# A two-layer image kernel: when the next image's rows are loaded and made, and where two inverse transforms stand

## The chip, the cores and the metric

The kernel runs on one core of a Trainium2 chip. Its time is device microseconds of one execution; the median of 3 runs of the kernel before is 3536.44 us (3534.05 to 3537.01). TensorE is PE, VectorE DVE, ScalarE ACT, GpSimd POOL; SyncE (SP) issues the DMAs.

## The reference

Two layers on x of shape (16, 32, 256, 256), in float32; each is x + layer(groupnorm(x)).

```python
def _gn(v, G=16, eps=1e-5):            # groups of two channels, over all rows and columns
    ...
    return ((g - m) / jnp.sqrt(s + eps)).reshape(v.shape)

# layer 0, of the normalised x
dh = x[:, :, 1:, :] - x[:, :, :-1, :]  # last row zero; dw alike along columns
diff_out = jnp.einsum('bchw,oc->bohw', jnp.concatenate([x, dh, dw], axis=1), conv_w) + conv_b
xf = jnp.fft.rfft2(x)                  # 2 x 32 x 32 low modes, each mixed over channels by its own matrix
fno_out = jnp.fft.irfft2(out_ft, s=(H, W))
# layer 1
out = jax.lax.conv_general_dilated(x, weight, (1, 1), [(1, 1), (1, 1)], ...) + bias   # 3 x 3

x = x + layer0(_gn(x))
x = x + layer1(_gn(x))
```

## The kernel before

Three phases follow each other: `spectra` (statistics of x and its forward transforms), `mixing` (the matrices of the modes), and `images`, which begins at about 1025 us and which alone is changed. It takes the 16 images one by one, and the engines work at two layers of neighbouring images.

An image is cut into NC = 16 chunks of 16 rows; partitions are 4 rows by 32 channels. Two chunks make a pair m, the unit of loads and stores (1 MB, in four DMAs of 256 KB). Pairs 0 and 1 (chunks 0 to 3, EC = 4) live in `xe`, which has two buffers by the parity of the image. Pairs 2 to 7 live in `x1`, of which there is one: pair m of the next image can be loaded only when pair m of this image has been stored. Layer 0's result, and then layer 1's, is added into the same place.

A chunk goes through a chain in each layer a:

- ACT, `produce(a, b, k)`: normalises chunk k of image b into `hn` (L908 and L910 in layer 0, L914 in layer 1) and rounds it to float16 in `win` (L917). `win` and `mid` hold RING = 4 chunks, so chunk k waits until PE is done with chunk k - 4.
- POOL, `low`: the remainder, in float16 too (L873).
- DVE, `skew`: copies both, moved by a row, into `mid` (L1000, two or three copies).
- PE, `layer0` or `layer1`: two steps p to a chunk, into a pair of PSUM banks. There are NP = 3 such pairs, and each use waits for the third last to be freed (the semaphore `freed`, counted by `unit`). A step of layer 0 also transforms the modes in `gi` along the columns (L1121).
- DVE, `evacuate`: adds PSUM into `x1` or `xe` (L985) and frees the banks; in layer 0 `row_statistics` (L992) follow.

`invert(b, i)`, four (IP) for an image, transforms the mixed modes `gm` of image b + 2 along the rows while layer 1 of image b runs: PE (L1172), ACT (L924) and DVE (L971), through one use of a PSUM pair. `INV` names the chunks of layer 1 behind which they stand: 2, 5, 8 and 11.

All is written out by hand. `body(b, ...)` of each engine starts at chunk 3 of layer 0, PE and DVE; after chunk 15 PE makes chunks 0, 1 and 2 of layer 0 of the next image while the statistics of layer 0's result go from DVE (L1009, L1011) over PE (`mean`, L1179, two) and ACT (the root, L942) back to DVE. Then follow the 16 chunks of layer 1. ACT makes chunks 0 to 3 of the next image before the root, and chunks 4 to 6 between layer 1's chunks 12 to 15. `turns` calls the bodies: two written out, a loop of six turns of two images, and the last two.

SP (`load`, `store`, `load_modes`) works in order: a wait of one DMA holds all behind it. It stores pair m when layer 1's chunk 2m + 1 is out of PSUM. Its load of pair m of the next image comes behind store m + 1; the `xe` loads of image b + 2 come behind stores 1 and 2. `below0` is a small DMA for the last row of layer 0.

Of the kernel before, what the change touches and what calls it, by code (L numbers as in the profile page):

```python
# [59 lines left out]
NC = H // (J * GC)  # L60
# [6 lines left out]
EC = 4  # L67
INV = (2, 5, 8, 11)

# [598 lines left out]
def images(nc, x, cw, cb, w3, b3, t_inv_h, t_inv_w, mats, gmax, stat_d, modes_d, out):  # L668
    with ExitStack() as ctx:
# [112 lines left out]
        def made(a, b, k):  # L782

            if a == 1:
                c = 16 + k if is_(b, B - 1) else 20 + k + max(0, k - 12)
            elif k >= EC + RING - 1 or is_(b, 0):
                c = k
            else:
                c = k - 16 if k < EC else 2 * k - 7
            return 32 * b + c, c % 2  # L790
# [24 lines left out]
        def _(sp):  # L815
# [4 lines left out]
            def load(b, par, m):  # L820

                if m < 2:
                    wait(sp, xe_in[m], 64 * b)
                    step_over()
                    wait(sp, o_st[m], 64 * (4 * (b - 2) + 1))
                else:
                    wait(sp, x_in[m % 2], 64 * (3 * b + (m - 2) // 2))
                    step_over()
                    wait(sp, o_st[m % 2], 64 * (4 * (b - 1) + m // 2 + 1))
                start_load(sp, b, par, m)  # L830

            def store(b, par, m):
                sp.wait_ge(freed, unit(1, b, 2 * m + 1)[0] + 1)
                step_over()
                for r in range(J):
                    sp.dma_start(rows(out, b, m)[r], place(par, 2 * m, 2, slice(32 * r, 32 * r + 32))
                                 ).then_inc(o_st[m % 2], 16)

            def body(b, par, more, inverts):

                load(b, par, NC // 2 - 1)
                if inverts:
                    sp.wait_ge(inv_ps, IP * (b + 2))
                    load_modes(sp, b + 2)
                sp.wait_ge(skewed[0], NC * b + NC)

                sp.dma_start(mid[0][0:32, :, 0:1, :], win[0][96:128, :, GR - 1:GR, :]).then_inc(below0, 16)
                for m in range(NC // 2):
                    store(b, par, m)
                    if inverts and m in (1, 2):  # L850
                        load(b + 2, par, m - 1)
                    if more and m > 2:
                        load(b + 1, 1 - par, m - 1)

            load(0, 0, 2)
            load(0, 0, 3)
            sp.wait_ge(inv_ps, IP)
            load_modes(sp, 1)
            for m in range(4, 7):
                load(0, 0, m)  # L860
            for m in range(2):
                load(1, 1, m)
            turns(sp, body)
# [4 lines left out]
        def _(pool):  # L868
# [8 lines left out]
            def body(b, par, more, inverts):  # L877
# [5 lines left out]
                for k in range(NC):  # L883
                    low(1, b, k)
                    if more and 12 <= k < 15:
                        low(0, b + 1, k - 8)

# [5 lines left out]
        def _(act):  # L893
# [40 lines left out]
            def body(b, par, more, inverts):  # L934
# [9 lines left out]
                for k in range(NC):  # L944
                    produce(1, b, k, par)
                    if inverts and k - 3 in INV:
                        invert(b + 2, INV.index(k - 3), par)
                    if more and 12 <= k < 15:
                        produce(0, b + 1, k - 8, 1 - par)

# [14 lines left out]
        def _(dve):  # L965
# [72 lines left out]
            def body(b, par, more, inverts):  # L1038
                for k in range(EC - 1, NC):
# [4 lines left out]
                    elif more and k < NC - 1:  # L1044
                        skew(0, b + 1, k + RING - 1 - NC)
                    if inverts and k == 2 * EC:
                        constant_mode(b + 2)
# [8 lines left out]
                for k in range(RING - 1):  # L1056
                    if more and k + 1 < EC - 1:
                        evacuate(0, b + 1, k + 1, 1 - par)
                    skew(1, b, k)
                for k in range(NC):  # L1060
                    evacuate(1, b, k, par)
# [29 lines left out]
        def _(pe):  # L1091
# [90 lines left out]
            def body(b, par, more, inverts):  # L1182
                for p in range(2 * EC - 2, 2 * NC):
                    layer0(b, p, par)
                for p in range(2 * EC - 2 if more else 0):
                    layer0(b + 1, p, 1 - par)
                    if p in (1, 2):
                        mean(b, p - 1)
                if not more:
                    for i in range(2):  # L1190
                        mean(b, i)
                for p in range(2 * NC):
                    layer1(b, p)
# [173 lines left out]
```

## Time and profile before

| | us |
|---|---|
| median of 3 runs | 3536.44 |
| profiled execution | 3537.35 |
| its span | 3535.5 |
| busy: PE / DVE / ACT / POOL | 2824.3 / 2897.7 / 2132.8 / 1652.0 |
| mean granted clock of PE | 0.877 of 2.4 GHz |

The span runs from the first to the last instruction of one execution; busy times are shares of it in which an engine works, and they are averages over phases with different limits. A timeline has one row for an instruction, or for several that follow each other, with its start, its length and the idle time before it with what ended it. A window's row gives each engine's busy time in it; clock 1.00 is 2.4 GHz and 0.50 is 1.2 GHz.

### The profile page before, as it was taken

To read this page: it belongs to the slowest core of one execution; us is meant where nothing else is said; L and a number is where in the kernel's file an instruction comes from. 1 tells how busy PE (TensorE), PEld (TensorE's weight loads), DVE (VectorE), ACT (ScalarE), POOL (GpSimd) and SP (SyncE) were. 2 spreads that over 40 slices of the span, in tenths; PEclk is the share of its full clock that TensorE was granted. 3 is DMA by queue.
4 is the path that set the end of the run, shared out by engine and by line. 5 is a ranking of instruction groups with operands and counts; after the bars stand their busy time and mean duration, and the time that the engine had idled before them with its cause. 6 is when DMAs were issued, how large, how long until landed. Compare 5 with 4: busy or idle time off the path is not lost.

```text
span 3535.5 us, 100423 instructions
## 1 busy us (share of the span) xinstructions
PE 2824.3 (80%) x40520; PEld 1775.0 (50%) x40520; DVE 2897.7 (82%) x5744; ACT 2132.8 (60%) x2593; POOL 1652.0 (47%) x648
## 2 busy tenths in 40 slices
PE   3767767743338999898898999889889989899897
PEld 3766666642213545545454554545455454545545
DVE  7999999945459788988889798887979888888875
ACT  5888888858726555555455555545555554555544
POOL 4777777730044444444444444434444443444533
PEclk9777677775569999999999999999999999999998
DMA  6666666636571728355372826436282644628154
GB/s 197 203 201 203 197 199 200 208 62 129 119 128 29 161 51 186 71 129 119 81 168 44 187 66 134 112 89 151 61 187 52 148 109 92 137 63 192 42 128 97
DMA packets 491724, 453.34 MB, mean 128 GB/s; under 512 B 45141, under 2 KB 488917, under 8 KB 491222
## 3 DMA queue, kind: packets, MB, share of 16 engines
q1 hardware_dynamic: 491222, 446.36, 52.8%
q8 instruction: 349, 5.72, 0.7%
q14 instruction: 153, 1.25, 0.1%
HBM read 294.73 MB, written 142.61 MB: 124 GB/s over the span
## 4 chain that ended last, share of the span: by engine, by line
issue 30%; POOL 23%; PE 8%; DVE 7%; ACT 1%; DMA 1%; SPq 0%; POOLq 0%; ACTq 0%; DVEq 0%
POOL im_win L873 23%; PE ps L1156 5%; DVE im_mid L1000 3%; DVE im_x L985 1%; DVE im_bs L992 1%; PE ps L1137 1%; PE ps L1129 1%; PE ps L1121 1%; DMA im_x<-in_x_dram 1%; PE ps L1172 0%; DVE im_gi L971 0%; ACT im_win L917 0%; DVE im_xe L985 0%; POOLq L872 0%; ACT im_hn L914 0%
## 5 line engine op out<-in xcount | busy, mean ns | idle before, releaser
L873 POOL TENSOR_TENSOR im_win<-im_hn,im_win 128x1024 f16<-128x1024 f32 (+1 forms) x512 | 1101.6, 2154 | 1405.5 <-ACT im_win L917 1396.9
L1156 PE MATMUL ps<-im_mid,im_lw 128*32 128x512 f16 x9792 | 1092.6, 382 | 175.1 <-DVE im_mid L1000 140.3
L1000 DVE COPY im_mid<-im_win 64x2080 f16<-64x2080 f16 (+2 forms) x1152 | 935.9, 822 | 195.9 <-POOL im_win L873 187.8
L1156 PE MATMUL ps<-im_win,im_lw 128*32 128x512 f16 x9216 | 1085.3, 396 | 0.0
L1156 PEld LDWEIGHTS ps<-im_mid,im_lw 128*32 128x32 f16 x9792 | 667.5, 99 | 585.6 <-DVE im_mid L1000 170.4
L258 POOL TENSOR_TENSOR sp_lo<-sp_xt,sp_hi 128x2048 f16<-128x2048 f32 x128 | 522.1, 4079 | 225.6 <-DVE sp_hi L411 187.6
L917 ACT CAST im_win<-im_hn 128x1024 f16<-128x1024 f32 (+1 forms) x512 | 536.9, 1049 | 16.2
L908 ACT ACTIVATE im_hn<-im_x,im_scc 128x1024 f32<-128x1024 f32 x192 | 238.7, 1243 | 500.3 <-PE ps L1137 360.1
L985 DVE SCALAR_TENSOR_TENSOR im_x<-ps,im_q,im_x 128x1024 f32<-128x1024 f32 x384 | 492.7, 1283 | 54.7 <-PE ps L1156 43.5
L1156 PEld LDWEIGHTS ps<-im_win,im_lw 128*32 128x32 f16 x9216 | 467.2, 100 | 3.3
L1137 PE MATMUL ps<-im_win,im_lw 128*64 128x512 f16 x1536 | 436.8, 393 | 9.1 <-DVE im_mid L1000 9.1
L1137 PE MATMUL ps<-im_mid,im_lw 128*64 128x512 f16 (+1 forms) x1728 | 439.1, 368 | 2.3 <-issue 2.3
L1129 PE MATMUL ps<-im_win,im_lwr 128*128 128x512 f16 x1536 | 430.1, 390 | 0.2 <-POOL im_win L873 0.2
L914 ACT ACTIVATE im_hn<-im_x,im_sc 128x1024 f32<-128x1024 f32 x192 | 238.5, 1242 | 197.8 <-PE ps L1156 195.6
L339 DVE BATCH_NORM_STATS2 sp_st<-sp_xt 128x6 f32<-128x512 f32 x512 | 335.6, 678 | 9.3 <-DMA sp_xt<-in_x_dram 9.3
L1121 PE MATMUL ps<-im_iw,im_gi 128*128 128x256 f16 x2048 | 321.3, 281 | 25.5 <-issue 19.4
L474 PE MATMUL ps_y<-sp_th,sp_hi 128*128 128x66 f16 x4096 | 300.5, 220 | 21.5 <-issue 12.6
L474 PEld LDWEIGHTS ps_y<-sp_th,sp_hi 128*128 128x128 f16 x4096 | 302.1, 123 | 22.9 <-issue 13.3
L277 ACT ACTIVATE sp_xt<-sp_xt,sp_sn 128x1024 f32<-128x1024 f32 x256 | 305.1, 1254 | 0.0
L474 PE MATMUL ps_y<-sp_th,sp_lo 128*128 128x66 f16 x2048 | 293.1, 221 | 0.1
L1121 PEld LDWEIGHTS ps<-im_iw,im_gi 128*128 128x128 f16 x2048 | 165.1, 101 | 228.8 <-issue 158.4
L1137 PEld LDWEIGHTS ps<-im_win,im_lw 128*64 128x64 f16 x1536 | 127.8, 109 | 283.4 <-issue 217.1
(128 smaller groups left out, 3663.5 us busy)
## 6 DMA issues: line engine op xcount, KB each, us to landing
sp_xt<-in_x_dram SPq DMA_DIRECT2D x128, 1024.0 KB, 5.9
im_x<-in_x_dram SPq DMA_DIRECT2D x384, 256.0 KB, 5.2
out_dram<-im_x SPq DMA_DIRECT2D x384, 256.0 KB, 4.5
im_xe<-in_x_dram SPq DMA_DIRECT2D x128, 256.0 KB, 5.3
out_dram<-im_xe SPq DMA_DIRECT2D x128, 256.0 KB, 3.9
modes<-sp_xi SPq DMA_DIRECT2D x256, 32.0 KB, 4.2
modes_scratch<-mx_g SPq DMA_DIRECT2D x16, 512.0 KB, 8.4
im_gm<-modes_scratch SPq DMA_DIRECT2D x32, 256.0 KB, 6.4
```

The lines of the kernel that those rows point to most:

```text
L258: nc.gpsimd.tensor_tensor(lo[q % 2][:], xt[q][:], hi[q % NHI][:], ALU.subtract).then_inc(lo_out, 1)
L277: last = nc.scalar.activation(v, v, ACT.Identity, bias=sn[:, 1, q, g:g + 1], scale=sn[:, 0, q, g:g + 1])
L339: ins = nc.vector.bn_stats(st[:, c, :], xt[q][:, c].rearrange("p a w -> p (a w)"))
L474: last = nc.tensor.matmul(o, part[:, c, hh, wh * P:(wh + 1) * P], th[:, hl, hh, :], start=(k == 0), stop=(k == 5))
L873: nc.gpsimd.tensor_tensor(win[a][:, 1, g0:g0 + GC, X0:X0 + W + 1 - a], hn[h][:, :, 0:W + 1 - a], win[a][:, 0, g0:g0 + GC, X0:X0 + W + 1 - ...
L917: nc.scalar.copy(win[a][:, 0, g0:g0 + GC, X0:X0 + wd], hn[h][:, :, 0:wd]).then_inc(hi_out, 1)
L985: nc.vector.scalar_tensor_tensor(out=at, in0=ps[:, bank:bank + 2, :].rearrange("p a w -> p (a w)"), scalar=q[:, a:a + 1], in1=at, op0=ALU. ...
L1000: last = nc.vector.tensor_copy(to, of)
L1121: nc.tensor.matmul(ps[:, bank, W * i:W * (i + 1)], gi[par][:, r:r + J, :].rearrange("p h o -> p (h o)"), iw[:, hl, :], start=(i == hl == 0 ...
L1129: nc.tensor.matmul(ps[:, bank, W * at:W * (at + count)], lwr[:, wl].rearrange("p m o -> p (m o)"), rhs, start=False, stop=False, skip_grou ...
L1137: last = nc.tensor.matmul(ps[64 * half:64 * half + 64, bank, W * at:W * (at + count)], lw0[:, wl, half].rearrange("p m o -> p (m o)"), rhs ...
L1156: last = nc.tensor.matmul(ps[32 * j:32 * j + 32, bank, W * at:W * (at + count)], lw1[:, wl, j, dx, :], rhs, start=(dx == wl == xl == at == 0),
```

## The change

1. SP: load m (2 to 5) of the next image comes right behind store m. Load 6 stands at the start of the next body, ahead of the modes; load 7 behind the modes. `pace(b, k)` waits until k chunks of layer 0 are out of PE: load 7 for 5, the `xe` loads (now of image b + 1) for 8 and 11. The `xe` loads no longer wait for a store.
2. ACT and POOL make chunks 4 to 6 of the next image after layer 1's chunk 15; `made` counts accordingly.
3. `INV = (-1, -1, 4, 9)`: PE does inverses 0 and 1 behind the next image's chunk 2, ahead of layer 1's chunk 0, inverses 2 and 3 behind chunks 4 and 9. ACT takes them behind its chunks 1, 2, 7 and 12 of layer 1, DVE the first two behind its copies of chunks 1 and 2. The constant is added to the modes at chunk 14 (it was 8).
4. PE: both means stand behind the first chunk of the next image; the second stood a step later.

```diff
-INV = (2, 5, 8, 11)
+INV = (-1, -1, 4, 9)
+INV_HI = (1, 2, 7, 12)
...
             if a == 1:
-                c = 16 + k if is_(b, B - 1) else 20 + k + max(0, k - 12)
-            elif k >= EC + RING - 1 or is_(b, 0):
-                c = k
+                c = 16 + k if is_(b, B - 1) else 20 + k
             else:
-                c = k - 16 if k < EC else 2 * k - 7
+                c = k - 16 if k < EC and not is_(b, 0) else k
...
                 if m < 2:
+
                     wait(sp, xe_in[m], 64 * b)
                     step_over()
-                    wait(sp, o_st[m], 64 * (4 * (b - 2) + 1))
...
+            def pace(b, k):
+                sp.wait_ge(conv[0], 2 * NC * b + 2 * k)
+                step_over()
+
             def body(b, par, more, inverts):
 
-                load(b, par, NC // 2 - 1)
+                load(b, par, 6)
                 if inverts:
                     sp.wait_ge(inv_ps, IP * (b + 2))
                     load_modes(sp, b + 2)
+                pace(b, 5)
+                load(b, par, 7)
+                for m in range(2 if more else 0):
+                    pace(b, 8 + 3 * m)
+                    load(b + 1, 1 - par, m)
                 sp.wait_ge(skewed[0], NC * b + NC)
...
                 for m in range(NC // 2):
                     store(b, par, m)
-                    if inverts and m in (1, 2):
-                        load(b + 2, par, m - 1)
-                    if more and m > 2:
-                        load(b + 1, 1 - par, m - 1)
...
+                    if more and 2 <= m < 6:
+                        load(b + 1, 1 - par, m)
...
                 for k in range(NC):
                     produce(1, b, k, par)
-                    if inverts and k - 3 in INV:
-                        invert(b + 2, INV.index(k - 3), par)
-                    if more and 12 <= k < 15:
-                        produce(0, b + 1, k - 8, 1 - par)
+                    if inverts and k in INV_HI:
+                        invert(b + 2, INV_HI.index(k), par)
+                if more:
+                    for k in range(EC, EC + RING - 1):
+                        produce(0, b + 1, k, 1 - par)
...
                     skew(1, b, k)
+                    if inverts and k:
+                        invert(b + 2, k - 1, par)
...
-                    if p in (1, 2):
-                        mean(b, p - 1)
+                    if p == 1:
+                        mean(b, 0)
+                        mean(b, 1)
...
+                if inverts:
+                    invert(b + 2, 0)
+                    invert(b + 2, 1)
                 for p in range(2 * NC):
                     layer1(b, p)
```

How the instructions stand. SP in the first body, from the store of pair 1 on; `out_dram<-im_xe` and `out_dram<-im_x` are stores, `im_xe` and `im_x` loads, `im_o_st` counts stores landed. Before:

```order
L836 DMA out_dram<-im_xe 32x8x256 [waits im_ps_freed]
L836 DMA out_dram<-im_xe 32x8x256 x3
L723 DMA im_xe<-in_x_dram 32x8x256 [waits im_xe_in0,im_o_st0]
L723 DMA im_xe<-in_x_dram 32x8x256 x3
L836 DMA out_dram<-im_x 32x8x256 [waits im_ps_freed]
L836 DMA out_dram<-im_x 32x8x256 x3
L723 DMA im_xe<-in_x_dram 32x8x256 [waits im_xe_in1,im_o_st1]
L723 DMA im_xe<-in_x_dram 32x8x256 x3
L836 DMA out_dram<-im_x 32x8x256 [waits im_ps_freed]
L836 DMA out_dram<-im_x 32x8x256 x3
```

Now, the same place:

```order
L835 DMA out_dram<-im_xe 32x8x256 [waits im_ps_freed]
L835 DMA out_dram<-im_xe 32x8x256 x3
L835 DMA out_dram<-im_x 32x8x256 [waits im_ps_freed]
L835 DMA out_dram<-im_x 32x8x256 x3
L724 DMA im_x<-in_x_dram 32x8x256 [waits im_x1_in0,im_o_st0]
L724 DMA im_x<-in_x_dram 32x8x256 x3
L835 DMA out_dram<-im_x 32x8x256 [waits im_ps_freed]
L835 DMA out_dram<-im_x 32x8x256 x3
L724 DMA im_x<-in_x_dram 32x8x256 [waits im_x1_in1,im_o_st1]
L724 DMA im_x<-in_x_dram 32x8x256 x3
```

Each load of `im_x` waits for the store two rows above it, where before another pair's store lay between, and no `im_xe` load stands here. Those stand in layer 0, ahead of the small DMA into `im_mid` (SP, same body, now):

```order
L724 DMA im_x<-in_x_dram 32x8x256 [waits im_conv0,im_x1_in1]
L724 DMA im_x<-in_x_dram 32x8x256 x3
L724 DMA im_xe<-in_x_dram 32x8x256 [waits im_conv0,im_xe_in0]
L724 DMA im_xe<-in_x_dram 32x8x256 x3
L724 DMA im_xe<-in_x_dram 32x8x256 [waits im_conv0,im_xe_in1]
L724 DMA im_xe<-in_x_dram 32x8x256 x3
L855 DMA im_mid<-im_win 32x2x260 [waits im_skewed0]
```

They wait for `im_conv0`, PE's count of layer 0's steps.

DVE in the first body, from the edge of `mid` before layer 1 on; L985 (now L991) empties PSUM, L1000 (now L1006) copies rows, L971 (now L977) is an inverse's part. Before:

```order
L1055 MEMSET im_mid 64x2x130
L985 SCALAR_TENSOR_TENSOR im_xe<-ps,im_q,im_xe 128x1024
L1000 COPY im_mid<-im_win 64x2x1040 x2
L985 SCALAR_TENSOR_TENSOR im_xe<-ps,im_q,im_xe 128x1024
L1000 COPY im_mid<-im_win 64x2x1040 x4
L985 SCALAR_TENSOR_TENSOR im_xe<-ps,im_q,im_xe 128x1024
L1000 COPY im_mid<-im_win 64x2x1040
L1000 COPY im_mid<-im_win 64x2x780
L1000 COPY im_mid<-im_win 64x2x260
L992 BN_STATS im_bs<-im_xe 128x6 x2
L985 SCALAR_TENSOR_TENSOR im_xe<-ps,im_q,im_xe 128x1024
```

Now:

```order
L1061 MEMSET im_mid 64x2x130
L991 SCALAR_TENSOR_TENSOR im_xe<-ps,im_q,im_xe 128x1024
L1006 COPY im_mid<-im_win 64x2x1040 x2
L991 SCALAR_TENSOR_TENSOR im_xe<-ps,im_q,im_xe 128x1024
L1006 COPY im_mid<-im_win 64x2x1040 x2
L977 TENSOR_TENSOR im_gi<-ps,im_gi 64x256x4 x2
L1006 COPY im_mid<-im_win 64x2x1040 x2
L977 TENSOR_TENSOR im_gi<-ps,im_gi 64x256x4 x2
L991 SCALAR_TENSOR_TENSOR im_xe<-ps,im_q,im_xe 128x1024
L1006 COPY im_mid<-im_win 64x2x1040
L1006 COPY im_mid<-im_win 64x2x780
```

The parts of two inverses stand between the copies of layer 1's chunks 1 and 2 and behind those of 2, ahead of the emptying of its first chunk; the first stood three chunks further on.

ACT in the first body, at layer 1's chunks 11 to 14; `im_scc` marks layer 0 of the next image, `im_sc` layer 1. Before:

```order
L914 ACTIVATE im_hn<-im_x,im_sc 128x4x256
L917 CAST im_win<-im_hn 128x4x256
L908 ACTIVATE im_hn<-im_x,im_scc 128x4x256
L910 ACTIVATE im_hn<-im_x,im_scc 128x4
L917 CAST im_win<-im_hn 128x4x257
L914 ACTIVATE im_hn<-im_x,im_sc 128x4x256
L917 CAST im_win<-im_hn 128x4x256
L908 ACTIVATE im_hn<-im_x,im_scc 128x4x256
L910 ACTIVATE im_hn<-im_x,im_scc 128x4
L917 CAST im_win<-im_hn 128x4x257
```

And now, from layer 1's chunk 15 on:

```order
L919 ACTIVATE im_hn<-im_x,im_sc 128x4x256
L922 CAST im_win<-im_hn 128x4x256
L913 ACTIVATE im_hn<-im_x,im_scc 128x4x256
L915 ACTIVATE im_hn<-im_x,im_scc 128x4
L922 CAST im_win<-im_hn 128x4x257
L913 ACTIVATE im_hn<-im_x,im_scc 128x4x256
L915 ACTIVATE im_hn<-im_x,im_scc 128x4
L922 CAST im_win<-im_hn 128x4x257
L913 ACTIVATE im_hn<-im_x,im_scc 128x4x256
L915 ACTIVATE im_hn<-im_x,im_scc 128x4
```

The next image's chunks 4 and 5 stood behind layer 1's chunks 12 and 13 and now stand behind 15.

## Rows read from the trace of the kernel before

**Rows 1.** The page: the span, and PE's busy time and instructions.

```profile
span 3535.5 us, 100423 instructions
...
PE 2824.3 (80%) x40520; PEld 1775.0 (50%) x40520; DVE 2897.7 (82%) x5744; ACT 2132.8 (60%) x2593; POOL 1652.0 (47%) x648
```

**Rows 2.** Windows, one image each: length, busy time (instructions) by engine, granted clock, DMA.

```profile
2061.55:2213.30 151.75, 139.18 (x1748) 76.70 (x1748) 131.10 (x161) 85.33 (x90) 68.95 (x32) 0.97 0.52 116
2213.30:2373.63 160.33, 141.60 (x1748) 76.56 (x1748) 131.10 (x162) 85.26 (x90) 68.78 (x32) 0.95 0.49 110
3305.12:3448.87 143.75, 126.77 (x1594) 70.46 (x1594) 114.45 (x148) 67.35 (x69) 61.05 (x28) 0.96 0.46 104
```

**Rows 3.** ACT's timeline, late in layer 1: start, us, engine, line, operation, [idle before <-releaser].

```profile
2130.54 1.24 ACT L908 ACTIVATE im_hn<-im_x,im_scc 128x1024 f32<-128x1024 f32 x1 [5.59 <-DMA im_x<-in_x_dram]
...
2133.06 1.24 ACT L914 ACTIVATE im_hn<-im_x,im_sc 128x1024 f32<-128x1024 f32 x1
```

**Rows 4.** DVE's timeline, same stretch.

```profile
2137.55 3.26 DVE L1000 COPY im_mid<-im_win 64x2080 f16<-64x2080 f16 x2 [7.68 <-POOL im_win L873]
```

**Rows 5.** SP's queue, same stretch: issue of the parts of a store and a load.

```profile
2108.49 3.48 SPq L836 DMA_DIRECT2D out_dram<-im_x  x4
...
2121.82 3.10 SPq L723 DMA_DIRECT2D im_x<-in_x_dram  x4
```

**Rows 6.** Windows of PE, same stretch.

```profile
2136.10:2140.85 4.75, 0.01 (x1) 1.00 0.44 78
2140.85:2144.70 3.85, 3.84 (x41) 0.56 0.38 81
```

**Rows 7.** Waits over the whole span: us in total, times, longest.

```profile
ACT im_hn L908 <- DMA im_x<-in_x_dram: 138.8, 36, 14.4
```

**Rows 8.** Windows of PE: the statistics (three), an inverse transform, the loop's turn.

```profile
2060.25:2062.80 2.55, 0.00 (x1) 1.00 0.00 0
...
2072.80:2076.50 3.70, 0.03 (x4) 1.00 0.00 0
...
2076.50:2080.30 3.80, 3.77 (x36) 0.56 0.00 0
...
2091.20:2093.20 2.00, 2.00 (x44) 1.00 0.94 212
...
2310.50:2314.80 4.30, 0.00 (x0) 1.00 1.04 214
```

**Rows 9.** ACT's timeline, early in layer 1.

```profile
2083.64 1.24 ACT L914 ACTIVATE im_hn<-im_x,im_sc 128x1024 f32<-128x1024 f32 x1 [5.42 <-PE ps L1156]
2084.91 1.04 ACT L917 CAST im_win<-im_hn 128x1024 f16<-128x1024 f32 x1
...
2087.55 1.24 ACT L914 ACTIVATE im_hn<-im_x,im_sc 128x1024 f32<-128x1024 f32 x1 [1.59 <-PE ps L1156]
...
2093.20 2.03 ACT L924 CAST im_gi<-ps 64x1024 f16<-64x1024 f32 x2 [3.33 <-PE ps L1172]
...
2101.13 1.24 ACT L914 ACTIVATE im_hn<-im_x,im_sc 128x1024 f32<-128x1024 f32 x1 [1.45 <-PE ps L1156]
```

**Rows 10.** The page's DMA issues: count, KB each, median us to landing.

```profile
im_x<-in_x_dram SPq DMA_DIRECT2D x384, 256.0 KB, 5.2
out_dram<-im_x SPq DMA_DIRECT2D x384, 256.0 KB, 4.5
```

**Rows 11.** POOL's timeline, the first subtraction of layer 1.

```profile
2071.14 2.06 POOL L873 TENSOR_TENSOR im_win<-im_hn,im_win 128x1024 f16<-128x1024 f32 x1 [9.97 <-ACT im_win L917]
```

**Rows 12.** DVE's timeline, the statistics and the start of layer 1.

```profile
2064.32 0.22 DVE L1018 SCALAR_TENSOR_TENSOR im_vv<-im_dm,im_mv 128x1 f32<-128x1 f32 x1
...
2073.24 3.18 DVE L1000 COPY im_mid<-im_win 64x2080 f16<-64x2080 f16 x2 [2.98 <-POOL im_win L873]
...
2076.45 1.28 DVE L985 SCALAR_TENSOR_TENSOR im_xe<-ps,im_q,im_xe 128x1024 f32<-128x1024 f32 x1
...
2095.26 2.46 DVE L971 TENSOR_TENSOR im_gi<-ps,im_gi 64x1024 f16<-64x1024 f32 x2 [1.19 <-ACT im_gi L924]
```

More of the change, by code:

```diff
@@ L849, in body @@
                     store(b, par, m)
-                    if inverts and m in (1, 2):
-                        load(b + 2, par, m - 1)
-                    if more and m > 2:
-                        load(b + 1, 1 - par, m - 1)
-            load(0, 0, 2)
-            load(0, 0, 3)
+                    if more and 2 <= m < 6:
+                        load(b + 1, 1 - par, m)
+            for m in range(2, 4):
+                load(0, 0, m)
             sp.wait_ge(inv_ps, IP)
             load_modes(sp, 1)
-            for m in range(4, 7):
+            for m in range(4, 6):
                 load(0, 0, m)
-            for m in range(2):
-                load(1, 1, m)
             turns(sp, body)
@@ L884, in body @@
                     low(1, b, k)
-                    if more and 12 <= k < 15:
-                        low(0, b + 1, k - 8)
+                if more:
+                    for k in range(EC, EC + RING - 1):
+                        low(0, b + 1, k)
             for k in range(EC + RING - 1):
@@ L945, in body @@
                     produce(1, b, k, par)
-                    if inverts and k - 3 in INV:
-                        invert(b + 2, INV.index(k - 3), par)
-                    if more and 12 <= k < 15:
-                        produce(0, b + 1, k - 8, 1 - par)
+                    if inverts and k in INV_HI:
+                        invert(b + 2, INV_HI.index(k), par)
+                if more:
+                    for k in range(EC, EC + RING - 1):
+                        produce(0, b + 1, k, 1 - par)
             scales(0, 0)
@@ L1045, in body @@
                         skew(0, b + 1, k + RING - 1 - NC)
-                    if inverts and k == 2 * EC:
+                    if inverts and k == NC - 2:
                         constant_mode(b + 2)
```

## The prediction

> **What bounds the kernel now.** I read the page first, then the trace cut into images, then the waits, then the queues of ScalarE (ACT), VectorE (DVE) and SyncE (SP) in one image. The profiled execution took 3537.35 us, 1.85 more than its span of 3535.5 [rows 1] and 0.9 more than the median of 3536.44; the sum below is made against 3537.35. PE is busy for 80% of the span [rows 1], and the third phase, the images, fills all from about 1025 us on. The change is in that phase alone.
>
> From one statistics point (the aggregation, L1009) to the next an image takes 151.75 us, or 160.33 where a loop of two images turns around, or 143.75 for the one whose layer 1 carries no inverse transforms [rows 2]. Inside such a period PE stands still in two places.
>
> *Place 1, late in layer 1.* ACT must normalise row chunk 4 of the next image (its load is `im_x`, pair m=2) between chunks 12 and 13 of layer 1. It waits 5.59 us for the load, and that late chunk holds back layer 1's chunk 13 behind it, which starts at 2133.06 [rows 3]; DVE then waits 7.68 us for POOL [rows 4]. The load could have followed the store of the same rows, which SP issued at 2108.49, but it was issued at 2121.82, behind the next store [rows 5]. PE stands still for 4.75 us (2136.10 to 2140.85) and for the 3.85 us after it has a clock of 0.56 instead of 1.00 [rows 6]: 3.85 x (1 - 0.56) = 1.7 us more. Together 6.45 us. ACT's wait on a DMA of `im_x` sums to 138.8 us in 36 waits [rows 7]. 15 of these, one in each period, are of the kind in rows 3 (5.1 to 7.6 us); most others are 1.3 us long, where ACT would have waited for PE anyway.
>
> *Place 2, the statistics.* PE waits for the mean until 2062.80 (2.55 us), works through three chunks of the next image, stands still for 3.70 us until the first rows of layer 1 are ready, then runs 3.80 us at 0.56 (1.7 us lost) [rows 8].
>
> Between these, layer 1 runs at PE's pace, a chunk in 3.91 us (ACT's chunks that PE releases start at 2083.64 and 2087.55 [rows 9]), and layer 0 at that of DVE.
>
> **The change, part by part.**
>
> *Loads.* A load of pair m (2 to 5) now follows the store of pair m at once, and the two `im_xe` loads leave this stretch for layer 0, where SP waits on conv counts. In the layer 1 stretch 14 transfers of 1 MB in four parts (8 stores, 2 xe loads, 4 of the 5 x loads; the fifth and sixth follow at its end) become 12. SP now waits on each store. A store takes about 3.5 us to issue and its last part 4.5 us to land, a load 3.1 and 5.2 [rows 5, 10]. A turn of store, wait, load is thus at most 3.5 + 4.5 + 3.1 = 11.1 us, while PE makes a pair of chunks in 7.8 us, or 8.8 with its share of the inverses. SP so falls behind by some 2.3 us in each of the four turns, 9 in all. Pair 2 is then asked for at 2108.49 + 3.5 + 3.5 = 2115.5 instead of 2121.82, and landed by about 2124. Pair 3 lands about 2135, pair 6 about 2168, some 21 us after the end of layer 1.
>
> *Next row buffers last.* ACT and POOL make chunks 4, 5 and 6 of the next image after chunk 15 of layer 1. ACT can make chunk 15 when chunk 11 is out of PE, say at T. It takes 1.24 + 1.04 = 2.3 us [rows 9] and chunk 4 then 2.5 (start to start, 2130.54 to 2133.06 [rows 3]), POOL 2.1 [rows 11]: chunk 4 is there at T + 7, and DVE asks for it after chunk 13, at T + 9. Chunks 5 and 6 are there at T + 10 and T + 12; PE needs them from T + 17. So the edit costs nothing as long as pair 2 is landed at T + 2.3, which is about 2134 on the old scale, against 2124. The cover is 10 us for pair 2 and 4 for pair 3. Pair 6 is needed when chunk 8 of layer 0 is out, six chunks or some 24 us after the end of layer 1, of which it uses 21. The xe loads are issued when chunks 7 and 10 of layer 0 are out and are needed at 12 and 14, that is 4 or 5 chunks or 16 to 20 us later, against 3.1 + 5.2 = 8.3. Modes are loaded before them and needed 60 us later.
>
> Place 1 then goes: 15 x 6.45 = 97 us. Its bounds: nothing, if another load takes the place, and 15 x 7.0 = 105.
>
> *The second mean ahead of chunks 1 and 2.* PE waits for `im_vv`, made by DVE at 2064.32 + 0.22 [rows 12], instead of starting chunk 1 at 2062.80: 1.75 us longer. The square root comes earlier, but DVE has its own work until about 2067.1, so layer 1's first chunk gains some 0.2 us only. The delay moves the end of chunk 2 from 2072.80 to 2074.5, inside the old standstill, so it costs nothing by itself.
>
> *Two inverses in the standstill.* One is 2.00 us of PE at full clock [rows 8]. Two go from 2074.5 to 2078.5. Layer 1, which began at 2076.50 at a clock of 0.56 and had its first chunk done at 2083.64, now begins at 2078.5 at full clock: chunk 0 is done at 82.3, chunk 1 at 86.2 (times less 2000 from here on). What is late next is DVE and ACT. ACT takes 2.03 us for each inverse [rows 9], ahead of chunks 2 and 3, DVE 2.46 [rows 12]. ACT: first inverse until 78.5, chunk 2 until 80.8, second inverse until 82.8, chunk 3 until 85.1, POOL until 87.2. DVE: first inverse until 81.0, copies of chunk 2 from 82.9 to 84.3, second inverse until 86.8, PSUM of chunk 0 (1.28 us [rows 12]) until 88.1, copies of chunk 3 until 89.5. PE's chunk 2 needs the PSUM that the second inverse frees (86.8, instead of 86.2) and its second half the copies (89.5, instead of 88.8). So chunk 2 is done at 91.5, chunk 4 at 99.3. Before, chunk 4 was done at 2101.13 [rows 9] with one inverse behind it, and now with two: 1.8 + 2.0 = 3.8 us. Against it stand DVE's copies beside POOL: a pair took 3.18 us there [rows 12] instead of the 1.4 that I used. One such pair on the path makes it 2.0, and a standstill of 2 us or more could bring the slow clock back (1.7). I take 2.5 us, nearer the former. Bounds: from a loss of 2 (all of these together) to a gain of 5.5 (the 3.7 + 1.7 that the standstill and its clock cost).
>
> The Trainium skill, in SBUF — State Buffer, section "Who interferes with whom", says that a 2-port copy on DVE and a GpSimd instruction exclude each other for the whole instruction. By it each of DVE's pairs of copies could wait for one whole POOL subtraction. The trace agrees in size: 1.4 + 2.06 is 3.5, and it shows 3.18. With all three early pairs so, the gain from the inverses would be gone; this is rival A.
>
> 14 images carry inverses in layer 1: 14 x 2.5 = 35 us.
>
> The Trainium skill, in DMA: Bandwidth & Descriptors, section "Anatomy of one DMA — SWDGE (gpsimd) path", says that a semaphore wait stops the issuing sequencer, not the DMA engines. That speaks against loads behind their own stores, as the next store waits too; rows 5 and 10 price it above, at 2.3 us a turn.
>
> *Sum:* 3537.35 - 97 - 35 = 3405 us, 3.7% less. The 4.30 us standstills where the two-image loop turns [rows 8] stay.
>
> **Rivals.**
>
> A. *Place 1 goes, the inverses give nothing.* For it: DVE is busy for 131.10 of 151.75 us [rows 2], and its first chunks of layer 1 also carry the row statistics. Against it: it stood still for 3 us there. Time: 3537 - 97 = 3440.
>
> B. *The wait on loads moves, it doesn't go.* SP falls behind by more than I count, because loads and stores then share the engines, and pairs 3 to 6 come late to layer 0. For it: DMA is busy nearly without a break in that stretch now. Against it: two transfers of 1 MB less in it, and 3 to 10 us of cover. With half of place 1 left: 3537 - 48 - 20 = 3469.
>
> C. *Slower.* The queues at layer 1's start block each other: ACT holds chunk 2 for an inverse that PE hasn't made, DVE holds the copies for ACT, and PE stands still at each of the first four chunks with a slow clock after each. To eat 97 us it must cost 7 us a period, and from about 9 us the kernel is slower by 30: 3565. It decides once PE starts layer 1 later than about 2086 on the old scale. Against it: my chain of the queues has layer 1 under way at 2078.5.
>
> D. *The paced xe loads come late* (needed by the first rows of the next image): each period then loses up to 5 us: 3405 + 70 = 3475. Their 8 us of cover speak against it.
>
> **How the numbers follow.** The forecast 0.60, A 0.20, B 0.09, C 0.05, D 0.06. The forecast's own range is 3537 - 105 - 14 x 5 = 3362 to about 3425. The range of 8 in 10 takes in A and ends within B: 3370 to 3465. A measurement of this kernel tells 0.2%, some 7 us. Faster: all but C and a small part of D and B, 0.93; no change 0.02; slower 0.05.
>
> **What would show it.** Right: no wait of ACT for `im_x` of 5 us before chunk 4 of the next image; no DVE wait of 7 us for POOL in late layer 1; PE busy at full clock from the second mean to layer 1; SP's loads of pair 2 about 7 us after its store starts; a period of about 141.5 to 143 us (150 at loop turns), 137 for the last full one. Wrong: waits for `im_x` or `im_xe` in layer 0; a standstill of over 3 us in layer 1's chunks 2 to 4, with a clock of 0.56 after it; a period above 145 us.

## The result and the profile after

| | kernel before | changed kernel |
|---|---|---|
| median, us | 3535.65 (4 runs) | 3497.34 (4 runs, 3493.57 to 3499.73) |
| profiled execution, us | 3537.35 | 3495.96 |
| its span | 3535.5 | 3494.1 |
| busy DVE / PE / POOL | 2897.7 / 2824.3 / 1652.0 | 3007.9 / 2826.8 / 1641.0 |

The ratio of the changed kernel to the one before is 0.9891, interval 0.9874 to 0.9908: 38 us faster. The forecast was 3405 us, with a range of 3370 to 3465. The direction was right; the gain is 38 us where 132 were forecast, and the time lies outside the range.

The page of the changed kernel, its busy times and DVE's group of copies (busy, mean ns of one, idle before):

```profile
span 3494.1 us, 100457 instructions
...
PE 2826.8 (81%) x40520; PEld 1780.4 (51%) x40520; DVE 3007.9 (86%) x5744; ACT 2131.7 (61%) x2593; POOL 1641.0 (47%) x648
...
L1006 DVE COPY im_mid<-im_win 64x2080 f16<-64x2080 f16 (+2 forms) x1152 | 1052.1, 922 | 47.4 <-POOL im_win L877 40.3
```

DVE is 110 us busier with the same 5744 instructions; the 1152 copies of rows take 922 ns each and alone make up 116 us of it (they took 935.9 us before, 822 ns each). Time was not saved on DVE: waits turned into longer copies.

The changed kernel, one image a window, of the three kinds shown in [rows 2]:

```profile
2051.80:2201.07 149.27, 138.25 (x1748) 75.95 (x1748) 138.94 (x162) 85.22 (x90) 68.22 (x32) 0.98 0.51 118
2201.07:2358.65 157.58, 141.22 (x1748) 77.28 (x1748) 138.90 (x161) 85.19 (x90) 68.24 (x32) 0.95 0.48 112
3272.28:3407.50 135.22, 125.66 (x1594) 72.38 (x1594) 114.57 (x148) 67.42 (x69) 59.99 (x28) 0.97 0.45 111
```

Periods of 151.75, 160.33 and 143.75 us became 149.27, 157.58 and 135.22. The one without inverses gained 8.5 us (137 was forecast), those with inverses 2.5 and 2.75 (141.5 to 143 was forecast, and 150 at a turn of the loop). So the shortfall comes with the images that carry inverses.

The load that ACT waited for is there. SP's queue in the changed kernel (start, us to issue, operation), from the store of pair 2 on:

```profile
2102.95 3.04 SPq L835 DMA_DIRECT2D out_dram<-im_x  x4
2109.57 1.85 SPq L724 DMA_DIRECT2D im_x<-in_x_dram  x4
...
2119.87 2.17 SPq L724 DMA_DIRECT2D im_x<-in_x_dram  x4
...
2130.18 1.86 SPq L724 DMA_DIRECT2D im_x<-in_x_dram  x4
...
2140.07 2.52 SPq L724 DMA_DIRECT2D im_x<-in_x_dram  x4
```

The load follows its store by 6.6 us (7.0 forecast; 13.3 in [rows 5]), and from one load to the next it takes 10.2 us on the mean (at most 11.1 forecast). ACT's waits for such a load fell from the 138.8 us of [rows 7] to 32.5:

```profile
ACT im_hn L913 <- DMA im_x<-in_x_dram: 32.5, 16, 13.0
```

The two places where the time went. First layer 1's chunk 2. The changed kernel's DVE, from its second inverse part on (start, us, line, operation):

```profile
2074.42 2.46 DVE L977 TENSOR_TENSOR im_gi<-ps,im_gi 64x1024 f16<-64x1024 f32 x2
2076.91 1.28 DVE L991 SCALAR_TENSOR_TENSOR im_xe<-ps,im_q,im_xe 128x1024 f32<-128x1024 f32 x1
2078.11 4.44 DVE L1006 COPY im_mid<-im_win 64x2080 f16<-64x2080 f16 x3
```

Its POOL at that time:

```profile
2075.15 2.07 POOL L877 TENSOR_TENSOR im_win<-im_hn,im_win 128x1024 f16<-128x1024 f32 x1 [2.20 <-ACT im_win L922]
2077.37 2.08 POOL L877 TENSOR_TENSOR im_win<-im_hn,im_win 128x1024 f16<-128x1024 f32 x1 [0.15 <-ACT im_win L922]
2079.73 2.19 POOL L877 TENSOR_TENSOR im_win<-im_hn,im_win 128x1024 f16<-128x1024 f32 x1 [0.28 <-ACT im_win L922]
```

And windows of its PE, at this place (two) and at the late one (two):

```profile
2079.10:2082.60 3.50, 0.00 (x0) 1.00 0.00 0
2082.60:2086.40 3.80, 3.79 (x40) 0.55 0.05 12
2131.79:2133.50 1.71, 0.01 (x2) 1.00 1.09 227
2137.60:2138.40 0.80, 0.00 (x0) 1.00 1.09 383
```

DVE's three copies for chunk 3 take 4.44 us while three POOL subtractions stand back to back, of which they meet the last two. PE has nothing until they end (2082.55), 3.50 us, and then runs 3.80 us at a clock of 0.55. Each of the 14 images that carry inverses has this standstill of 3.5 us. Second, the end of layer 1: standstills of 1.71 and 0.80 us (the window holds 0.80 of 1.0) at full clock. The same 14 images have these two as well; the one without inverses, whose next rows stand last too, has neither. DVE there, in the same columns, with POOL at the next image's rows from 2130.81 on:

```profile
2124.44 3.19 DVE L1006 COPY im_mid<-im_win 64x2080 f16<-64x2080 f16 x2
...
2128.86 4.58 DVE L1006 COPY im_mid<-im_win 64x2080 f16<-64x2080 f16 x2
...
2134.95 3.59 DVE L1006 COPY im_mid<-im_win 64x2080 f16<-64x2080 f16 x3
```

```profile
2128.29 2.07 POOL L877 TENSOR_TENSOR im_win<-im_hn,im_win 128x1024 f16<-128x1024 f32 x1 [1.23 <-ACT im_win L922]
2130.81 2.07 POOL L877 TENSOR_TENSOR im_win<-im_hn,im_win 128x1028 f16<-128x1028 f32 x1 [0.44 <-ACT im_win L922]
2133.32 2.08 POOL L877 TENSOR_TENSOR im_win<-im_hn,im_win 128x1028 f16<-128x1028 f32 x1 [0.44 <-ACT im_win L922]
2135.84 2.08 POOL L877 TENSOR_TENSOR im_win<-im_hn,im_win 128x1028 f16<-128x1028 f32 x1 [0.43 <-ACT im_win L922]
```

### The profile page after: what moved, and what is told of

It is laid out like the page before. It is cut to its first block, busy times and chain, and to the rows that moved or that the text cites. A ratio compares the mean times of both kernels' runs of the same rounds, so it can differ in the third digit from the quotient of the medians.

```text
span 3494.1 us, 100457 instructions
## 1 busy us (share of the span) xinstructions
PE 2826.8 (81%) x40520; PEld 1780.4 (51%) x40520; DVE 3007.9 (86%) x5744; ACT 2131.7 (61%) x2593; POOL 1641.0 (47%) x648
## 4 chain that ended last, share of the span: by engine, by line
issue 29%; POOL 22%; DVE 11%; PE 7%; ACT 1%; POOLq 0%; DVEq 0%; ACTq 0%
POOL im_win L877 22%; DVE im_mid L1006 5%; PE ps L1164 4%; DVE im_x L991 2%; DVE im_bs L998 2%; PE ps L1145 1%; DVE im_gi L977 1%; PE ps L1137 1%; PE ps L1129 1%; DVE im_xe L991 1%; PE ps L1180 0%; POOLq L876 0%; ACT im_gi L929 0%; ACT im_win L922 0%; ACT im_hn L919 0%
## 5 line engine op out<-in xcount | busy, mean ns | idle before, releaser
L877 POOL TENSOR_TENSOR im_win<-im_hn,im_win 128x1028 f16<-128x1028 f32 (+1 forms) x512 | 1090.8, 2131 | 1372.3 <-ACT im_win L922 1368.2
L1164 PE MATMUL ps<-im_mid,im_lw 128*32 128x512 f16 x9792 | 1059.5, 373 | 112.9 <-DVE im_mid L1006 106.9
L1006 DVE COPY im_mid<-im_win 64x2080 f16<-64x2080 f16 (+2 forms) x1152 | 1052.1, 922 | 47.4 <-POOL im_win L877 40.3
L1164 PE MATMUL ps<-im_win,im_lw 128*32 128x512 f16 x9216 | 1053.1, 387 | 0.0
L1164 PEld LDWEIGHTS ps<-im_mid,im_lw 128*32 128x32 f16 x9792 | 657.9, 97 | 505.1 <-DVE im_mid L1006 152.1
L922 ACT CAST im_win<-im_hn 128x1028 f16<-128x1028 f32 (+1 forms) x512 | 536.9, 1049 | 16.2
L991 DVE SCALAR_TENSOR_TENSOR im_x<-ps,im_q,im_x 128x1024 f32<-128x1024 f32 x384 | 492.8, 1283 | 54.1 <-PE ps L1164 43.1
L1164 PEld LDWEIGHTS ps<-im_win,im_lw 128*32 128x32 f16 x9216 | 458.1, 98 | 0.0
L475 PEld LDWEIGHTS ps_y<-sp_th,sp_hi 128*128 128x128 f16 x4096 | 308.5, 125 | 18.2 <-issue 10.2
```

What stands on the lines that cost most here:

```text
L475: last = nc.tensor.matmul(o, part[:, c, hh, wh * P:(wh + 1) * P], th[:, hl, hh, :], start=(k == 0), stop=(k == 5))
L877: nc.gpsimd.tensor_tensor(win[a][:, 1, g0:g0 + GC, X0:X0 + W + 1 - a], hn[h][:, :, 0:W + 1 - a], win[a][:, 0, g0:g0 + GC, X0:X0 + W + 1 - ...
L922: nc.scalar.copy(win[a][:, 0, g0:g0 + GC, X0:X0 + wd], hn[h][:, :, 0:wd]).then_inc(hi_out, 1)
L991: nc.vector.scalar_tensor_tensor(out=at, in0=ps[:, bank:bank + 2, :].rearrange("p a w -> p (a w)"), scalar=q[:, a:a + 1], in1=at, op0=ALU. ...
L1006: last = nc.vector.tensor_copy(to, of)
L1164: last = nc.tensor.matmul(ps[32 * j:32 * j + 32, bank, W * at:W * (at + count)], lw1[:, wl, j, dx, :], rhs, start=(dx == wl == xl == at == 0),
```

## The experiments

All times are medians; ratios are to the kernel before, run beside them.

| kernel | us | ratio, interval |
|---|---|---|
| changed kernel | 3497.3 | 0.9891, 0.9874 to 0.9908 |
| loads | 3457.0 | 0.977, 0.9754 to 0.9787 |
| loads_rowslast | 3461.8 | 0.9786, 0.9768 to 0.9804 |
| loads_paced | 3445.4 | 0.9739, 0.9723 to 0.9755 |
| rows_between | 3501.6 | 0.9903, 0.9887 to 0.992 |
| inverses_alone | 3552.1 | 1.0052, 1.0034 to 1.007 |
| act_order | 3449.2 | 0.9771, 0.9739 to 0.9802 |
| dve_order | 3499.4 | 0.991, 0.9875 to 0.9944 |
| two_gap_late | 3420.8 | 0.9679, 0.9663 to 0.9695 |
| one_gap | 3410.9 | 0.965, 0.9633 to 0.9667 |
| one_gap_rows13 | 3445.4 | 0.9744, 0.9728 to 0.9761 |
| one_gap_means | 3428.6 | 0.9706, 0.969 to 0.9723 |
| pool_short | 3278.5 | 0.9263, 0.9241 to 0.9285 |
| change_paced | 3448.4 | 0.9753, 0.9736 to 0.9769 |
| two_gap_late_paced | 3380.9 | 0.9563, 0.9547 to 0.9579 |
| one_gap_paced | 3373.6 | 0.9554, 0.9524 to 0.9584 |

The first theory after the result was that DVE's copies are held back by POOL (called the port theory in the expectations), early through the inverses and late through the next rows; its rivals were that the loads gave less than forecast, or that the inverses alone cost the time.

**1. loads.** The kernel before with point 1 of the change alone, and with it the constant of point 3 at chunk 14, since the modes now come later.

> The kernel before with SP's new order alone (loads behind the stores that free their rows, xe loads and load 7 paced in layer 0); rows, means and inverses stand as before. Theory (port): the loads are worth what the forecast said, some 6.5 us a period or more, and the change lost it elsewhere: 3535 - 15 x 6.5 = 3438 us, no wait of 5 us for im_x in late layer 1. Rival (loads): the new order itself gives only what the change gave, 2.5 us a period, since SP's waits or the DMA engines take the rest: 3495 to 3500 us.

3457.0 us, 79 us less: 5.3 us a period of the 6.45 forecast. The rival's 3495 to 3500 is out; the theory's 3438 was 19 us too good. What is left of place 1 in its trace is a standstill of PE of 1.1 to 1.2 us late in layer 1, in each image with inverses.

**2. loads_rowslast.** And the next rows last:

```diff
                     produce(1, b, k, par)
-                    if more and 12 <= k < 15:
-                        produce(0, b + 1, k - 8, 1 - par)
+                if more:
+                    for k in range(EC, EC + RING - 1):
+                        produce(0, b + 1, k, 1 - par)
```

> As the run before it, and chunks 4 to 6 of the next image made after layer 1's chunk 15, as in the change; inverses and means stay as in the kernel before. Theory (port): four rows in a row on POOL hold back DVE's copies of layer 1's last chunks, and PE stands still for 1.7 + 0.8 us in each of 15 periods: 35 to 45 us more than with the loads alone, about 3475. Rival (inverses alone): the place of the rows costs nothing, the same time as with the loads alone within 5 us, and the inverses took all that is missing.

3461.8: within 5 us, as the rival said, and not 3475. The place of the rows as such is worth nothing that can be told, though PE's late standstill is 2.0 us here, where the loads alone had 1.2.

**3. rows_between.** That edit taken out of the changed kernel.

> The changed kernel with one edit undone: chunks 4 to 6 of the next image stand behind layer 1's chunks 12, 13 and 14 again. Theory (port): it gets back the two late standstills, 15 x 2.5 to 3 us: 3497 - 40 = 3457. Rival (inverses alone): no change, 3497. A third way, that the early place makes ACT late for layer 1's chunks 13 to 15: slower than 3497.

3501.6 against 3497.3, intervals that overlap: no change, again the rival. In its trace one late standstill of PE, of 2.50 us, stands in the place of the two. Between them these runs put the shortfall on the inverses and means, and on what these bring about late in layer 1: 3497.3 - 3461.8 = 35.5 us lost, where 35 gained were forecast.

**4. inverses_alone.** The kernel before with points 3 and 4 of the change (the constant stays at chunk 8), old loads, old rows.

> The kernel before with the inverses and the means moved as in the change, and nothing of the loads or the next rows. Theory (the inverse edit loses 2.5 us an image): 3535 + 35 = 3570, if its loss adds to the late wait for a load. Rival: the late wait for the load hides it, since SP issues that load after a store whose time moves along with PE: 3535 within 10.

3552.1, slower by 0.5% with an interval clear of 1: between theory and rival. The inverse edit loses by itself, 18 us here. Why it is half of the 35.5 isn't shown: in one image ACT waits 3.39 us for the load instead of 5.59, but PE's late standstill is 5.96 us instead of 4.75.

**5. one_gap.** One inverse ahead of layer 1 in place of two:

```diff
-INV = (-1, -1, 4, 9)
-INV_HI = (1, 2, 7, 12)
+INV = (-1, 3, 7, 11)
+INV_HI = (2, 6, 10, 14)
...
-                    if inverts and k:
-                        invert(b + 2, k - 1, par)
+                    if inverts and k == 2:
+                        invert(b + 2, 0, par)
```

> The changed kernel with one inverse ahead of layer 1 instead of two (the others behind chunks 3, 7 and 11 of PE); ACT takes it behind chunk 2, DVE behind its copies of chunk 2. Theory (port and queues): in the change ACT's two inverses delay chunks 2 to 5, so that three POOL operations stand back to back while DVE has to copy chunk 3 (4.44 us instead of 1.47), PE waits 3.5 us and then runs 3.8 us at half clock. With one inverse the standstill before layer 1 is filled just so and this stall goes: 14 x 3.5 to 5 us less than the change, 3430 to 3450. Rival: the port has no part, each inverse that leaves the standstill costs its 2.0 us of PE in layer 1: 3497 + 28 = 3525.

3410.9: 86 us less than the change, more than the 47 to 67 expected. It alters three things, though: the number, and both queues' order. The next three runs keep two inverses and alter only the order.

**6. two_gap_late.** PE as in the change; ACT's early parts behind its chunks 2 and 3, DVE's both behind its copies of chunk 2:

```diff
-INV_HI = (1, 2, 7, 12)
+INV_HI = (2, 3, 7, 12)
...
-                    if inverts and k:
-                        invert(b + 2, k - 1, par)
+                    if inverts and k == 2:
+                        invert(b + 2, 0, par)
+                        invert(b + 2, 1, par)
```

> The changed kernel, PE's order kept (two inverses ahead of layer 1); ACT takes them behind its chunks 2 and 3 of layer 1 instead of 1 and 2, DVE both behind its copies of chunk 2. Theory (queue order): ACT no longer holds chunk 2 for an inverse that PE has not made; chunks 3 to 5 come 2 us earlier, and the stall in chunk 2 shrinks: 14 x 2 to 3 us less than 3497, some 3460, and never as good as one inverse (3411), since 4.9 us of DVE's inverse parts still stand before its copies of chunk 3. Rival (two inverses are too many wherever they stand): within 10 us of 3497.

3420.8, 76.5 us less (5.5 an image), not the 37 expected: nearly as good as one inverse. So most of one_gap's gain is order, and the place ahead of layer 1 holds two inverses well: against loads_rowslast, which has inverses and means where they stood, it is 41 us, 2.9 an image, where 2.5 were forecast. The copies for chunk 3 in this kernel, and POOL beside them:

```profile
2042.11 1.47 DVE L1006 COPY im_mid<-im_win 64x2080 f16<-64x2080 f16 x3
```

```profile
2035.63 2.19 POOL L877 TENSOR_TENSOR im_win<-im_hn,im_win 128x1024 f16<-128x1024 f32 x1 [2.45 <-ACT im_win L922]
2039.90 2.08 POOL L877 TENSOR_TENSOR im_win<-im_hn,im_win 128x1024 f16<-128x1024 f32 x1 [2.09 <-ACT im_win L922]
```

They take 1.47 us, since POOL's subtraction ended at 2041.98, just before them. Its PE, where it first stands still in layer 1:

```profile
2036.90:2038.40 1.50, 0.01 (x1) 1.00 0.00 0
2038.40:2042.20 3.80, 3.76 (x72) 1.00 0.02 4
```

The standstill of 3.50 us for the copies is gone. PE waits one step earlier instead, 1.50 us, for the PSUM that DVE's second inverse part frees (0.35 us in the changed kernel), and the 3.80 us behind it run at full clock.

**7. act_order** is the first hunk of that diff alone, **8. dve_order** the second alone.

> The changed kernel with ACT's order alone altered: its two early inverse parts stand behind layer 1's chunks 2 and 3 instead of 1 and 2; DVE keeps the first between its copies of chunks 1 and 2. Theory: ACT's hold on chunk 2 is the first link of the chunk 2 stall (three POOL rows then stand back to back in front of DVE's copies of chunk 3), so this alone gives most of the 76 us that both orders gave: 3430 to 3445. Rival: it is DVE's inverse part ahead of its copies of chunk 2 that costs, and ACT's order alone gives under 20 us: 3477 or more.

> The changed kernel with DVE's order alone altered: both early inverse parts behind its copies of chunk 2; ACT keeps them behind its chunks 1 and 2. Theory: ACT still makes chunk 2 only 2 us after the first inverse, so DVE waits for POOL instead of working: 0 to 20 us slower than 3497. Rival: most of the 76 us: 3430 to 3445.

3449.2 lies 4 us above its theory's bounds and far from its rival's; 3499.4 is within its theory's. ACT's order gives 48 of the 76.5 us, DVE's alone nothing, and 28 more once ACT's is right. So the first link is ACT: it held layer 1's chunk 2 for an inverse that PE was still making. In the changed kernel it waited 3.17 us for it, and then four chunks came in a bunch:

```profile
2066.55 2.03 ACT L929 CAST im_gi<-ps 64x1024 f16<-64x1024 f32 x2 [3.17 <-PE ps L1180]
2068.48 1.24 ACT L919 ACTIVATE im_hn<-im_xe,im_sc 128x1024 f32<-128x1024 f32 x1
...
2072.75 1.24 ACT L919 ACTIVATE im_hn<-im_xe,im_sc 128x1024 f32<-128x1024 f32 x1
...
2074.98 1.24 ACT L919 ACTIVATE im_hn<-im_x,im_sc 128x1024 f32<-128x1024 f32 x1
...
2077.33 1.25 ACT L919 ACTIVATE im_hn<-im_x,im_sc 128x1024 f32<-128x1024 f32 x1
```

**9. pool_short.** POOL's subtraction in the changed kernel covers 32 of 256 columns; the rest of the low part is left out:

```diff
-    nc.gpsimd.tensor_tensor(win[a][:, 1, g0:g0 + GC, X0:X0 + W + 1 - a], hn[h][:, :, 0:W + 1 - a], ...
+    nc.gpsimd.tensor_tensor(win[a][:, 1, g0:g0 + GC, X0:X0 + W // 8], hn[h][:, :, 0:W // 8], ...
```

> The changed kernel, with POOL's subtraction in the third phase cut to the first 32 of 256 columns (the rest of the low part is left out); everything else, each wait too, stays. Theory (port): DVE's copies no longer wait behind POOL, the copies of layer 1's chunk 3 take 1.5 us instead of 4.4, the 3.5 us standstill of PE in chunk 2 and its 1.7 us of slow clock go: 14 x 5 = 70 us less, at most 3430. Rival (queue order): DVE itself has too much ahead of chunk 3 (two inverse parts of 2.46 us), the standstill shrinks by less than 1 us and the time stays within 20 us of 3497.

3278.5, 219 us less than the changed kernel, three times what the theory gave. Its page, and the copies for chunk 3:

```profile
L1006 DVE COPY im_mid<-im_win 64x2080 f16<-64x2080 f16 (+2 forms) x1152 | 725.3, 639 | 29.2 <-POOL im_win L877 22.2
...
1982.05 1.70 DVE L1006 COPY im_mid<-im_win 64x2080 f16<-64x2080 f16 x3
```

DVE's copies, untouched, take 639 ns each instead of 922: 327 us less on DVE. So it is POOL's running that lengthens them. The queues of ACT and DVE stand as in the changed kernel, yet the copies for chunk 3 take 1.70 us instead of 4.44 and PE waits 0.29 us for them, so DVE's two inverse parts ahead of them don't make the standstill by themselves. How much of the 219 us is that, and how much that POOL hands its rows on 1.65 us earlier, this run can't tell.

**10. one_gap_paced.** ACT waits ahead of each of the three next rows for layer 1's chunks 12, 13 and 14 to be out of PE:

```diff
                     for k in range(EC, EC + RING - 1):
+                        act.wait_ge(conv[1], 2 * NC * b + 2 * (k + 9))
                         produce(0, b + 1, k, 1 - par)
```

> One inverse ahead of layer 1 and the next rows last (3411 us), and ACT waits before each of these three rows until PE is done with layer 1's chunks 12, 13 and 14. Theory (port, late): POOL's rows then fall behind DVE's copies of chunks 14 and 15, not on them, and the long steps near chunks 11 to 13 (6.6 us instead of 3.9) go: 15 x 1.5 to 2.5 us less, 3375 to 3390. Rival (rows 13 was slower by 34 us because these rows came between ACT's rows of layer 1, or because they came late): pacing costs as well, 3411 to 3445.

3373.6: 37 us less than one_gap, 1 us below the theory's range. It is the lowest median of a kernel that leaves nothing out, 0.9554 of the kernel before; run 14 below lies within its interval. The same three copies at the end of layer 1, in one_gap and then in one_gap_paced:

```profile
2088.04 5.08 DVE L1006 COPY im_mid<-im_win 64x2080 f16<-64x2080 f16 x3
```

```profile
2068.44 3.20 DVE L1007 COPY im_mid<-im_win 64x2080 f16<-64x2080 f16 x3
```

**11. one_gap_rows13.** The three rows one chunk later than in the kernel before, between layer 1's.

> One inverse ahead of layer 1, as in the run that took 3411 us, and chunks 4 to 6 of the next image behind layer 1's chunks 13, 14 and 15 instead of all behind 15. Theory (port, late): POOL's rows are then spread at PE's pace, DVE's copies of chunks 13 to 15 wait less (in the earlier run 6.6 us lie between the emptying of chunks 11 and 12 or 12 and 13, where 3.9 or 5.9 would do): 15 x 1 to 2 us less, 3385 to 3395. Rival: the place of these rows is neutral as it was between 12 and last: 3411 within 7.

3445.4, 34 us slower where 16 to 26 faster was expected. Rows between layer 1's chunks delay these: DVE's copies for chunk 15 wait for POOL, whose turn a next row has taken, and PE stands still there for 2.55 us.

```profile
2112.63 3.31 DVE L1004 COPY im_mid<-im_win 64x2080 f16<-64x2080 f16 x3 [2.84 <-POOL im_win L877]
```

Behind layer 1's last chunk a pace helps; an interleaving does not.

**12. one_gap_means.** The second mean a step later, as before the change.

> One inverse ahead of layer 1 (3411 us), and the second mean a step later again, as in the kernel before. Theory: PE waits 1.75 us less at the statistics, but layer 1 still starts when its rows are there: within 7 us of 3411. Rival: the earlier square root is worth something to ACT's first row: 14 x 0.2 to 1 us slower. Other rival: PE ends its inverse 1.75 us earlier and ACT and DVE with it: up to 14 x 1.7 = 24 us faster.

3428.6, 18 us slower: a miss of all but the second line, whose size (3 to 14) it exceeds a little. The edit that I had priced at nothing is worth 18 us behind one inverse. With the later mean PE is done with its inverse sooner and then waits 1.79 and 1.06 us for DVE's copies at the start of layer 1, in one image of its trace, where one_gap waits 0.50; that this is all of the 18 us isn't shown.

**13 to 15.** The pace on the changed kernel, on two_gap_late, and on loads_rowslast.

> The changed kernel with one wait more: ACT holds each of the three next rows until PE is done with layer 1's chunks 12, 13 and 14. Theory (two separate losses, early and late): the late one is worth here what it was behind one inverse, 37 us: 3497 - 37 = 3460. Rival (the pace only helps where PE arrives early): 3497 within 10.

> Both early inverses kept ahead of layer 1, both orders (ACT behind chunks 2 and 3, DVE behind its copies of chunk 2), and the paced next rows. Theory (losses add): 3421 - 37 = 3384; then the plan of the change, with its queues in another order, is worth more than was forecast (3405). Rival: the two overlap: 3410 or more.

> SP's new order and the next rows last and paced; inverses and means as in the kernel before. Theory (port, late): rows last and unpaced was worth nothing (3462 against 3457); paced it gives 15 x 1.5 to 2.5 us: 3425 to 3440. Rival: the pace matters only with inverses moved: 3457 within 10.

3448.4 (49 us less than the change), 3380.9 (40 less than two_gap_late) and 3445.4 (16 less than loads_rowslast). The late loss is in the changed kernel too, and it adds to the early one: 76.5 + 48.9 = 125 expected from the parts, 116 measured together. With inverses where they stood, the pace gives less than the 22 to 37 expected; the late standstill that it removes is 2.0 us an image there and 2.7 in the changed kernel.

## Why the prediction was wrong

Two steps failed. The larger is the term of the two inverses: its copies for chunk 3 were priced as if POOL left them alone, 1.47 us where it was 4.44, and a gain of 35 us became a loss of 35.5. The other put the next rows last at nothing, where a pace for them gives 49 us back.

*Loads: right, a little dear.* The wait named as place 1 went, pair 2 was asked for 6.6 us after its store (7.0 forecast), no new wait for a load took its place (rivals B and D), and the period without inverses is 135.2 where 137 was forecast. Alone the new order gave 79 us against 97; the 1.2 us of standstill left late in layer 1 of 14 images is about what is missing. One wait of 12.96 us remains in the second image's layer 0, as before (14.38).

*Next rows last, priced at nothing: failed by omission.* My chain for them had ACT, POOL and the moment when DVE asks for each row; each was there in time. It didn't have what three POOL subtractions in a row do to the copies that DVE has to make meanwhile for layer 1. It costs 2.5 us and more of standstill in each image with inverses, and the pace that spreads them gives 49 us back; in the trace of change_paced both standstills are gone. That rows_between showed no gain had hidden this: the old place costs 2.50 us of standstill too.

*Second mean: priced at nothing.* Not tested on the changed kernel; behind one inverse it is a gain of 18 us.

*Two inverses in the standstill: mis-sized, with the wrong sign.* Forecast +2.5 us an image, bounds -2 to 5.5; measured, with the mean's edit in it, 35.5 / 14 = -2.5. The plan of PE was right: two inverses fit ahead of layer 1. The failing term is "copies of chunk 3 until 89.5", that is 27.9 us after the aggregation at 2061.55. They ended 30.75 us after it (2082.55 - 2051.80): 1.47 us had become 4.44. The 3.5 us standstill then brought the slow clock, 3.80 x 0.45 = 1.7 us. 2.8 + 1.7 = 4.5 us is nearly the whole of the early loss: chunk 2 was done at 34.7 us after the aggregation (2086.53) instead of 30.0. The rows of ACT and DVE ahead of these copies came within half a microsecond of the forecast. But ACT's chain in it ended with chunk 3 and left out chunks 4 and 5, whose POOL subtractions are the two that the copies met. With both orders put right the plan gave 41 us, more than the 35. The chain's own 3.8 us less 4.5 is -0.7 an image, not -2.5. Of the rest part is late: 2.7 us of standstill for the 2.0 of loads_rowslast, and 5.6 us on the mean where the two-image loop turns for 4.4 there (3.9 in the kernel before; the prediction had these stay). I had named both causes (3.18 us for a pair beside POOL, and 1.7 us of clock) and then took the value at which neither happens in full.

The balance, in the order loads, rows, inverses: loads 17.5 us less than forecast, rows last 5, inverses and means 70.5; together 93, where the forecast missed by 92. Part of the 70.5 is the late loss, which is larger behind the inverses (49 us back by the pace) than without them (16).

*Rivals.* None came out. A (the inverses give nothing, 3440) was nearest in kind, and it had the right mechanism. The rule of the Trainium skill that stands beside it (SBUF — State Buffer, "Who interferes with whom": a 2-port copy on DVE and a GpSimd instruction exclude each other) was worth more than the one pair that I charged: the 2.97 us between 1.47 and 4.44 are about one and a half POOL operations of 2.1 us. The traces agree: pool_short's copies take 639 ns against 922, and a copy caught by a subtraction ends only after it (numbers in the last section). C (ACT holds chunk 2 for an inverse, slow clock) described the first link of the chain, at a price that didn't arise: one standstill of over 3 us, not four. The rule on a sequencer's semaphore waits (DMA: Bandwidth & Descriptors, "Anatomy of one DMA — SWDGE (gpsimd) path") agrees with SP's turns of 10.2 us, and cost nothing that ACT's waits show.

## What to carry to other kernels

When an engine's work is put into another's standstill, follow the in-order queues of all engines that finish it: put each part behind the row that is needed next, not ahead of it. That order was worth 76.5 us here, twice what the change gave. Work that is off the critical path shouldn't be let loose in a bunch on an engine whose operations hold up another's; one wait that paces it gave 37 to 49 us behind moved inverses, and 16 without.

## What the runs showed of the hardware

POOL's subtractions lengthen DVE's copies of float16 rows: 922 ns on the mean in the changed kernel, 639 with short subtractions, and single groups of three from 1.47 to 4.44 and 5.08 us. Between these two kernels that is 327 us of DVE's time, more than I expected by far.

In the trace of the kernel before 157 of the 1152 single copies start with more than 0.3 us of a subtraction to go, and each of them ends 0.55 to 0.57 us after that subtraction does, however much of it was left; a copy by itself takes 0.7 us or less. DVE's additions from PSUM take 1.28 us and its statistics 0.68 beside POOL as well as without it. In the changed kernel 246 copies are caught so, and 242 in change_paced, which is 49 us faster: it counts which copies are caught, not how many.

PE's clock stayed at 1.00 behind a standstill of 1.50 us (two_gap_late), and was 0.55 in the 3.80 us behind one of 3.50 us (changed kernel), both early in layer 1. The length alone doesn't tell: behind 2.42 us, early in layer 1 of act_order, it was 0.66 over 3.80 us in some images and 1.00 in others; and behind the 2.55 us before the mean, in [rows 8], it was 0.50 over the next 2.2 us (2062.80 to 2065.00), which the prediction left out.
